# A two-layer transformer on one core: second-layer up and down products as three products of halves, with the casts, maxima waits, norm and gate moved

### What is the reference?

```python
mod = silu(c) @ W_mod + b_mod                      # six vectors of 256 for each sequence
sh_msa, sc_msa, g_msa, sh_mlp, sc_mlp, g_mlp = split(mod, 6)
x = x + g_msa * attention(modulate(layernorm(x), sh_msa, sc_msa))   # 16 heads of 64
h2 = modulate(layernorm(x), sh_mlp, sc_mlp)
x = x + g_mlp * (gelu(h2 @ W1 + b1) @ W2 + b2)     # W1: 256 x 1024, W2: 1024 x 256
```

### Which lines change?

`hidden` splits into `hidden` for the first layer and `hidden_second`, which takes W1 and the tokens h2 in halves (`w1_high`, `w1_low`, `h2x`). `down_second` takes the activations and W2 in halves (`hact_high`, `hact_low`, `w2_high`, `w2_low`). The weights' halves are made once, in passes 8 to 10: a cast on ScalarE (`high_up`, `high_down`) and a subtraction on VectorE. The tokens' halves are made on VectorE (`halve_tokens2`), the activations' high part on VectorE and their low part on GpSimd (`high_hidden`, `low_hidden`). The low part of the q, k and v stage's tokens goes from GpSimd to VectorE (`halve_tokens`). ScalarE issues `unit_heads` ahead of `unit_exps`. GpSimd waits in every unit of the second layer for the bias that follows the maxima (`after_maxima`). On VectorE, `gate_down` and then `norm2` come behind `keep_turned` in unit 5; before, `norm2` came ahead of the unit's work and `gate_down` behind it. The second layer's `spread2` moves from unit 4 to unit 5. W1 is loaded into the place of `vz`, when the first layer's last attention has ended. Tensors of the first layer move so that the new ones overlie them (this part of the diff is left out below, as are the lines that call `high_up`, `low_up`, `high_down` and `low_down` at the units of `piece1_at` and `piece2_at`).

```diff
...
+        def piece1(w, i):
+            return w[:, i // 2, 512 * (i % 2):512 * (i % 2) + 512]
+        def piece2(w, i):
+            return w[:, 2 * i:2 * i + 2, :].rearrange("p k n -> p (k n)")
+        piece1_at = {(NB, 6): [0], (NB, 7): [1], (NB + 1, 0): [2], (NB + 1, 1): [3]}
+        piece2_at = {(NB + 2, 1): [0, 1], (NB + 2, 2): [2, 3]}
...
             def hidden(n, i):
-                L = n // NB
-                pe.wait_ge(ffn_in[L], 16 * (3 - 2 * L))
+                pe.wait_ge(ffn_in[0], 16 * 3)
                 pe.wait_ge(h2_ok.sem, h2_ok.at(n, 2))
-                if n >= NB and i == 0:
+                bank, full = claim(pe, "hid", n, i)
+                for j in range(2):
+                    c = (2 * (i // 2) + j) * P
+                    for k in range(FT):
+                        ins = mm(bank[:, j * NTOK:(j + 1) * NTOK], (w1[0], w3)[i % 2][:, k, c:c + P], h2[:, k, :], start=(k == 0), stop=(k == FT - 1))
+                ins.then_inc(full, 1)
+            def hidden_second(n, i):
+                if n == NB:
+                    pe.wait_ge(wl1_ok, 4)
+                pe.wait_ge(h2l_ok.sem, h2l_ok.at(n, 1))
+                if i == 0:
                     bank, full = R, hid_full.sem
...
                     bank, full = claim(pe, "hid", n, i)
-                ws, tile = ((w1[0], w3)[i % 2], 2 * (i // 2)) if L == 0 else (w1[1], 2 * i)
                 for j in range(2):
-                    c = (tile + j) * P
+                    c = (2 * i + j) * P
                     for k in range(FT):
-                        ins = mm(bank[:, j * NTOK:(j + 1) * NTOK], ws[:, k, c:c + P], h2[:, k, :], start=(k == 0), stop=(k == FT - 1))
+                        for e, (w, x) in enumerate([(w1_high, 0), (w1_low, 0), (w1_high, 1)]):
+                            ins = mm(bank[:, j * NTOK:(j + 1) * NTOK], w[:, k, c:c + P], h2x[:, x, k, :], start=(k + e == 0), stop=(k + e == FT + 1))
                 ins.then_inc(full, 1)
...
                 if t == 0:
-                    pe.wait_ge(w2_in, 16)
-                    pe.wait_ge(a_ok.sem, a_ok.at(n, 4))
+                    if n == NB:
+                        pe.wait_ge(wl2_ok, 4)
+                    pe.wait_ge(al_ok.sem, al_ok.at(n, 4))
                     pe.wait_ge(pjg_ok.sem, pjg_ok.at(min(n + 1, PASSES - 1), 1))
                 for k in range(HID[1]):
-                    ins = mm(R[:, t * D:(t + 1) * D], hact[:, k, t * P:(t + 1) * P], w2[1][:, k, :], start=(k == 0), stop=(k == HID[1] - 1))
+                    for e, (x, w) in enumerate([(hact_high, w2_high), (hact_low, w2_high), (hact_high, w2_low)]):
+                        ins = mm(R[:, t * D:(t + 1) * D], x[:, k, t * P:(t + 1) * P], w[:, k, :], start=(k + e == 0), stop=(k + e == HID[1] + 1))
                 if t == TT - 1:
...
             for n in range(1, PASSES + 2):
+                if n == NB:
+                    sp.wait_ge(av_full.sem, av_full.at(NB - 1, 2))
+                    sp.dma_start(w1[1], ins["W1"].rearrange("p (k n) -> p k n", k=FT)).then_inc(ffn_in[1], 16)
                 for m in passes(n - 1):
-                    if m == NB:
-                        sp.wait_ge(a_ok.sem, a_ok.at(NB - 1, 3))
-                        sp.dma_start(w1[1], ins["W1"].rearrange("p (k n) -> p k n", k=FT)).then_inc(ffn_in[1], 16)
                     sp.wait_ge(dng_ok.sem, dng_ok.at(m, 0))
...
-            def low_tokens(n):
-                pool.wait_ge(hh_ok.sem, hh_ok.at(n, 1))
-                g.tensor_tensor(hx[:, n % 2, 1, :, :], h[:, n % 2, :, :], hx[:, n % 2, 0, :, :].bitcast(F32), ALU.subtract).then_inc(hl_ok.sem, 1)
+            def after_maxima(n, u):
+                pool.wait_ge(bias_ok.sem, bias_ok.at(n, u + 1))
+            def low_hidden(n, i):
+                pool.wait_ge(ah_ok.sem, ah_ok.at(n, i + 1))
+                g.tensor_tensor(hact_low[:, 2 * i:2 * i + 2, :], hact[:, 2 * i:2 * i + 2, :], hact_high[:, 2 * i:2 * i + 2, :].bitcast(F32), ALU.subtract).then_inc(al_ok.sem, 1)
...
                 for u in range(UNITS):
+                    if n >= NB:
+                        for m, w in unit_at(n, u + 2):
+                            after_maxima(m, w)
                     if u == 0:
...
                             add_projected(m)
-                        for m in second(e):
-                            low_tokens(m)
-                        for m in passes(b):
+                        for m in first(b):
                             spread2(m)
                     if u == 5:
+                        for m in second(b):
+                            spread2(m)
                         for m in first(f):
...
                             add_down(m)
+                    if u in (0, 2):
+                        for m in second(d):
+                            low_hidden(m, u)
+                            low_hidden(m, u + 1)
...
+            def high_up(i):
+                act.wait_ge(ffn_in[1], 16)
+                a.copy(piece1(w1_high, i), piece1(w1[1], i)).then_inc(wh1_ok, 1)
+            def high_down(i):
+                act.wait_ge(w2_in, 16)
+                a.copy(piece2(w2_high, i), piece2(w2[1], i)).then_inc(wh2_ok, 1)
...
                         keep_turned(m, u)
-                    for m, v in unit_at(n, u + 2):
-                        for m in second(m):
-                            unit_exps(m, v)
-                    for m, v in unit_at(n, u + 3):
-                        for m in second(m):
-                            unit_heads(m, v)
+                    for what, ahead in ((unit_exps, 2), (unit_heads, 3)) if n < NB else ((unit_heads, 3), (unit_exps, 2)):
+                        for m, v in unit_at(n, u + ahead):
+                            for m in second(m):
+                                what(m, v)
                     for m in first(n):
...
-            def high_tokens(n):
+            def low_up(i):
+                dve.wait_ge(wh1_ok, i + 1)
+                v.tensor_tensor(piece1(w1_low, i), piece1(w1[1], i), piece1(w1_high, i).bitcast(F32), ALU.subtract).then_inc(wl1_ok, 1)
+            def low_down(i):
+                dve.wait_ge(wh2_ok, i + 1)
+                v.tensor_tensor(piece2(w2_low, i), piece2(w2[1], i), piece2(w2_high, i).bitcast(F32), ALU.subtract).then_inc(wl2_ok, 1)
+            def halve_tokens2(n):
+                dve.wait_ge(h2_ok.sem, h2_ok.at(n, 2))
+                v.tensor_copy(h2x[:, 0, :, :], h2[:, :, :]).then_inc(h2h_ok.sem, 1)
+                dve.wait_ge(h2h_ok.sem, h2h_ok.at(n, 1))
+                v.tensor_tensor(h2x[:, 1, :, :], h2[:, :, :], h2x[:, 0, :, :].bitcast(F32), ALU.subtract).then_inc(h2l_ok.sem, 1)
+            def high_hidden(n, i):
+                dve.wait_ge(a_ok.sem, a_ok.at(n, i + 1))
+                v.tensor_copy(hact_high[:, 2 * i:2 * i + 2, :], hact[:, 2 * i:2 * i + 2, :]).then_inc(ah_ok.sem, 1)
+            def halve_tokens(n):
                 dve.wait_ge(h_ok.sem, h_ok.at(n, 2))
                 v.tensor_copy(hx[:, n % 2, 0, :, :], h[:, n % 2, :, :]).then_inc(hh_ok.sem, 1)
+                dve.wait_ge(hh_ok.sem, hh_ok.at(n, 1))
+                v.tensor_tensor(hx[:, n % 2, 1, :, :], h[:, n % 2, :, :], hx[:, n % 2, 0, :, :].bitcast(F32), ALU.subtract).then_inc(hl_ok.sem, 1)
...
                             gate_projected(m)
-                    if u == 5:
-                        for m in second(b):
-                            norm2(m)
                     for m, w in unit_at(n, u + 1):
...
                             normalise_weights(m, w)
+                    if u == 6:
+                        for m in second(b):
+                            halve_tokens2(m)
                     for m, w in unit_at(n, u + 2):
...
                         keep_turned(m, u)
+                    if u == 5:
+                        for m in second(d):
+                            gate_down(m)
+                        for m in second(b):
+                            norm2(m)
+                    if u in (0, 2):
+                        for m in second(d):
+                            high_hidden(m, u)
+                            high_hidden(m, u + 1)
                     for m, w in unit_at(n, u + 3):
...
                             modulation(1)
-                    if u == 5:
-                        for m in second(d):
-                            gate_down(m)
                     if u == 1:
...
                         for m in second(e):
-                            high_tokens(m)
+                            halve_tokens(m)
                         for m in passes(b):
```

More of the change, by code:

```diff
@@ L99, in build @@
         wo = [sb("wo0", [P, KO[0], D]), sb("wo1", [P, KO[1], D])]
[L100 to L103, removed]
         X = sb("X", [P, NB, TT, D])
         pt = sb("pt", [P, RING, 512])
-        qk_odd = sb("qk_odd", [P, 4, 3, NTOK], F32R)
         osb = sb("osb", [P, RING, NTOK])
@@ L112, in build @@
         vf = area[:, :].rearrange("p (s t c) -> p s t c", s=2, t=TT)
-        vz = sb("vz", [P, 2, TT, HEADS, 32])
```

(33 more changed lines are left out.)

### What did one profiled run look like?

How to read it: one execution, slowest core, us unless ns; L and a number is a source line. 1 busy time by engine, 2 the same in 40 slices (tenths; PEclk the granted TensorE clock), 3 DMA queues, 4 the chain that set the end, 5 groups by cost and what they waited for, 6 DMA issues and landing times.

```text
span 931.8 us, 16923 instructions
## 1 busy us (share of the span) xinstructions
PE 832.9 (89%) x6288; PEld 649.0 (70%) x6288; DVE 600.4 (64%) x1472; ACT 446.8 (48%) x1174; POOL 140.8 (15%) x137
## 2 busy tenths in 40 slices
PE   4747689998999988878988999999999999999997
PEld 1335457777667767667877788788787887887775
DVE  4675886968779674765665566666665665664710
ACT  2225445454453453545443745637456457465421
POOL 1211222112122020101000101011111010110111
PEclk8768789999999999989999999999999999999999
DMA  8240000000000000000010101001000010010000
GB/s 308 85 186 2 1 12 1 19 1 19 18 1 19 1 18 18 1 2 12 6 46 19 50 1 36 1 2 35 1 19 18 1 36 1 1 35 1 15 22 34
DMA packets 12544, 25.71 MB, mean 28 GB/s; under 512 B 2040, under 2 KB 7184, under 8 KB 11952
## 3 DMA queue, kind: packets, MB, share of 16 engines
q1 hardware_dynamic: 12464, 24.63, 7.8%
HBM read 22.46 MB, written 2.16 MB: 26 GB/s over the span
## 4 chain that ended last, share of the span: by engine, by line
PE 68%; DVE 19%; ACT 5%; issue 5%; DVEq 0%; POOL 0%; POOLq 0%; ACTq 0%
PE T L483 9%; PE T L340 8%; PE V L445 6%; PE T L363 6%; PE R L466 6%; PE R L500 6%; PE T L352 6%; DVE nm L1060 5%; PE T L382 4%; PE T L319 3%; PE T L491 2%; ACT pt L828 2%; ACT pt L818 2%; PE R L483 2%; PE T L393 2%
## 5 line engine op out<-in xcount | busy, mean ns | idle before, releaser
L828 ACT ACTIVATE pt<-T,negb 128x256 f32<-128x256 f32 x256 | 117.8, 475 | 58.5 <-DVE negb L1069 58.4
L483 PE MATMUL T<-h,ffn 128*128 128x256 f32 x576 | 135.3, 386 | 3.5 <-ACT pt L828 1.7
L1091 DVE TENSOR_TENSOR qk<-T,qk 128x512 fp32r<-128x512 f32 x64 | 44.3, 691 | 129.0 <-ACT qk L794 129.0
L483 PEld LDWEIGHTS T<-h,ffn 128*128 128x128 f32 x576 | 107.8, 192 | 21.1 <-issue 6.0
L340 PE MATMUL T<-hx,w_high 128*128 128x256 f32 x512 | 108.1, 294 | 4.1 <-issue 2.2
L818 ACT ACTIVATE pt<-T 128x512 f32<-128x512 f32 x128 | 66.1, 604 | 75.4 <-PE T L416 75.4
L840 ACT COPY osb<-V 128x256 f32<-128x256 f32 x64 | 23.9, 373 | 161.0 <-PE V L445 160.5
L1060 DVE TENSOR_REDUCE nm<-T 128x2 f32<-128x512 f32 x128 | 79.4, 682 | 32.4 <-PE T L393 30.8
L1078 DVE TENSOR_SCALAR pt<-pt,rinv 128x256 f32<-128x256 f32 x256 | 95.5, 436 | 2.2
L1066 DVE TENSOR_REDUCE negm<-T 128x2 f32<-128x512 f32 x128 | 82.0, 681 | 16.0 <-PE T L352 15.9
L340 PEld LDWEIGHTS T<-hx,w_high 128*128 128x128 f32 x512 | 84.4, 192 | 4.6 <-issue 4.4
(11 more groups left out here) (143 smaller groups left out, 1420.2 us busy)
## 6 DMA issues: line engine op xcount, KB each, us to landing
g<-gates SPq DMA_DIRECT2D x24, 256.0 KB, 3.3
w_raw<-in_W_qkv SPq DMA_DIRECT2D x1, 3072.0 KB, 9.8
X<-in_x SPq DMA_DIRECT2D x8, 256.0 KB, 10.4
ffn<-in_W SPq DMA_DIRECT2D x2, 1024.0 KB, 6.3
out<-X SPq DMA_DIRECT2D x8, 256.0 KB, 2.5
w_raw<-in_adaT SPq DMA_DIRECT2D x2, 768.0 KB, 5.8
w_raw<-in_W_mod SPq DMA_DIRECT2D x2, 768.0 KB, 8.6
wo<-in_W_out SPq DMA_DIRECT2D x1, 1024.0 KB, 12.0
```

The lines of the kernel that those rows point to most:

```text
L483: ins = mm(bank[:, j * NTOK:(j + 1) * NTOK], ws[:, k, c:c + P], h2[:, k, :], start=(k == 0), stop=(k == FT - 1))
L828: ins = a.activation(weight(n, 2 * u + hh)[:, c], bank[:, c], ACT.Exp, bias=negb[:, u % 2, hh, t:t + 1], scale=SCALE[1], accum_out=rsum[:, ...
```

### How fast was the old version?

| | |
|---|---|
| median of 3 runs | 933.77 us (932.62 to 933.97) |
| profiled execution, its own time | 933.61 us |
| span of the profile | 931.8 us |
| TensorE (PE) busy | 832.9 us, 89% |
| VectorE (DVE) busy | 600.4 us, 64% |
| ScalarE (ACT) busy | 446.8 us, 48% |
| GpSimd (POOL) busy | 140.8 us, 15% |

### What happened to the run time?

Change in run time: +1.5%.

The changed kernel takes 947.36 us (median of 4 runs, 945.31 to 948.33), the kernel before 933.87 us beside it: a ratio of 1.0146, 95% interval 1.0128 to 1.0164. It is slower by 13.5 us.

What follows compares the result with a forecast made beforehand. TensorE was taken to set the second layer's pace: 933.8 - 15.6 (products) - 2 (earlier cast) + 1 (tail) + 0.8 (halving weights) = 918 us, shaded to 917; 8 in 10 between 908 and 926.

Steps and rivals of the forecast that it cites:

- halving the weights once: Casting the two second-layer weights once may cost another 0.5 to 1 us; 0.8 in the sum.
- Casting q and k ahead of the exponentials: Second layer: issuing these casts first releases the scores earlier; counted as 2 us gained over eight passes.
- Three products of halves instead of each float32 product: Up and down stages: 0.38 us instead of 0.45 per product, about 1.2 us per stage, 15.6 us over 13 stages.
- The added casts and subtractions: VectorE and GpSimd: about 1.26 us each, 5 us per pass, fitting in the idle time of both engines.
- The tail: After the passes, nothing hides the new links: net loss of about 1 us.
- The links named: Tail: late norm about 0.6 us, halving of the tokens about 1, last cast and GpSimd subtraction about 1.8.
- The late norm: Tail: the last norm, behind the gate of the pass before, waits for the down products, about 0.6 us late.
- The halving of the tokens: Tail: adds about 1 us.
- shorter products: Tail: the two last products and the down product preceding them give back roughly 2.5 us.
- The strongest way to the other side: Passes: added VectorE work, some 4 us, stalls TensorE over 2.4 us per pass; near 940 us; slower given 0.05.

### Why was the prediction wrong?

The prediction was 917 us, faster; the kernel takes 947.36 us, slower than the 933.87 us before. Its sum took 15.6 us off for the products and 2 for the earlier cast, added 1 for the tail and 0.8 for halving the weights once, and put all other added work at nothing. The 0.8 was not taken apart by a run.

- **Casting q and k ahead of the exponentials, forecast as a gain of 2 us: this is the step that failed, and the main cause of the outcome.** The prediction took it that an earlier cast releases the next scores earlier. That much came: in the kernel before TensorE idles 1.0 us per pass, in short waits ahead of scores, and with the order alone changed these are gone. But the cast needs q and k products that TensorE makes late in each unit (a pair of heads, eight to a pass), and ScalarE works in order, so the exponentials wait with it, and the prediction left out what waits for the exponentials. TensorE writes six banks in turn, and where a unit takes a seventh turn, in units 7, 0 and 5, that turn falls on the bank that still holds the same unit's scores: 1.7, 1.7 and 0.3 us of waiting in every pass, 3.7 us together. With the exponentials first again and all else as changed, the kernel took 926.41 us: this order costs 21 us, and all other parts together make the kernel faster than before, by 7.3 us beside the same runs of before (933.71). Put alone into the kernel before, the order raised the time from 933.7 to 949.56 us with the same waits. With the order put back in units 7 and 0 only, the kernel took 928.80 us. So the waits are the bank's turn in these units, and not a slower chain everywhere.
- **Three products of halves instead of each float32 product, forecast at 15.6 us less in the passes.** The size was right: eight products fell from 3.60 to 2.97 us, which is 2.5 us for the 32 of a pass, and with the exponentials first the eight passes, from the first scores of the second layer to the last, took 505.6 us instead of 521.3, 15.7 less. That this meets the forecast to a tenth is in part luck: a pass in the middle became 2.97 us shorter, 2.4 of it TensorE's work and 0.6 its idle time, and the first pass 2.3 us longer. In the changed kernel the waits eat all of it, and the passes take 527.6 us.
- **The added casts and subtractions, forecast to fit in the idle time of VectorE and GpSimd.** That holds only with the other moves. With the products of halves alone, all orders as before, a pass stayed at 63.5 us, TensorE's idle time rose from 1.0 to 2.8 us per pass, and the kernel took 940.24 us. GpSimd's waits behind the maxima (9.0 us) and the moved norm and gate (4.8) are what makes the added work fit: together 13.8 us. The prediction had left GpSimd's waits out of the sum. They pay because work on GpSimd and VectorE at the same time stretches VectorE's instructions: without the waits the cast of the tokens takes 1.21 us instead of 0.43 and the scores behind it come late, which is 0.57 of the 0.94 us that the waits are worth in a pass; four normalisations of weights go from 1.14 to 2.2 us. The Trainium skill, SBUF — State Buffer, section "Who interferes with whom", says that the two engines share a pair of ports, and that when VectorE works in a mode that uses both of its ports, whichever of the two begins holds the pair for the whole instruction while the other is blocked; among VectorE's instructions it names casts and tensor_scalar as such that can enter that mode. The traces agree as far as the lengths go: 1.14 against 2.2 us for four tensor_scalar, 0.43 against 1.21 to 1.43 us for a cast.
- **The tail, forecast at a net loss of 1 us, lost 9.0** (54.3 us from the last scores to the end before, 63.3 after). The links named were real, their sizes were not. 2.5 of the 9.0 us come ahead of the last output projection, which the forecast didn't count: there the transposes of the last norm but one start 6.0 us after the last scores instead of 2.9, and the up product behind them 10.0 us instead of 6.8. The late norm counted 0.6 us in the forecast; with norm and gate put back the tail was 3.3 us shorter. The halving of the tokens counted 1 us and took 2.2, as the cast ran beside GpSimd. Of the 2.5 us that shorter products were to give back, 1.2 came, in the down product ahead of the last norm. Then TensorE idled 2.37, 3.30 and 3.20 us for the new links, its granted clock fell to 0.64 and was about 0.8 of full speed on average behind that, and the last down product took 7.37 us, where it takes 5.98 at full clock and took 7.14 as float32.

The strongest way to the other side named in the prediction, added VectorE work in the chain of casts, maxima and exponentials that stalls TensorE by over 2.4 us per pass, had the right chain and the wrong source for the changed kernel: TensorE waits 3.7 us per pass for exponentials, and it is the issue order on ScalarE that delays them. It did come true with the products of halves alone: idle time of 2.8 us per pass, 940.24 us. With the order the only thing undone, the 926.41 us lie just above the range that was given, 908 to 926; the distance from 917 is mostly the tail, which lost 9.8 us in that run (64.1 against 54.3) where the forecast had 1.

### What carries over to other kernels?

Before moving an instruction ahead on an engine that works in order, ask what it waits for and what then waits behind it; a cast that needs products made late in the unit makes everything behind it late. With buffers taken in turn, count the turns of each stage: where a stage takes one more than there are buffers, the producer waits for the consumer of the same stage, and a delay of that consumer can become a stall: here 1.7 us in two such units of each pass, 0.3 in a third. And a change in several parts should be timed part by part: here one part cost 21 us, the others together gained 7, and the products that looked like the gain were worth nothing without GpSimd's waits and the moved norm and gate.

### What did the runs show of the hardware?

Simultaneous work on GpSimd and VectorE was dearer than expected: in passes 11 to 14 a VectorE normalisation of 128x256 took 1449 ns at most beside GpSimd's work and 356 ns at most with GpSimd held back, a cast of 128x512 1.21 us and 0.43, and the waits that hold GpSimd back gave 9.0 us although they add nothing but waiting. In the tail, TensorE idled 2.37 us and then 3.30, and the granted clock was 0.64 in the 4 us that hold most of this idle time and 0.81 in the 11 us behind, a mixture of its two levels of 1.2 and 2.4 GHz; the up product and the last down product took 7.58 and 7.37 us there, where the float32 products at full clock had taken 7.14. ScalarE's change between the exponentials and the next function stands in the timeline as a table load of 1.28 us per change. One of them comes in unit 0, one of the units that waited: in the changed kernel it stands between the cast and the exponentials, so these start 1.9 us after the cast does and not 0.48 as in unit 7; with the exponentials first it runs ahead of both. The Trainium skill, ScalarE: Activation LUTs, section "What ACT_TABLE_LOAD costs", gives about 1283 ns for the load itself, and the traces agree.
